# The delta stage's steps in another order, and key sums by a column of ones

## The chip, the cores and the metric

The kernel is one program that runs on all 8 cores of a Trainium2 chip (two dies of four cores). Each core does the whole of the sequence-wide work and its own eighth of the output positions. The metric is the device time of the slowest core in microseconds. A matmul in float32 shows in the trace as two TensorE records, each with its own weight load.

## The reference, cut to what matters

Two decoder layers: linear attention, cross attention and a ternary feed-forward, then gated delta attention, retention and a gene feed-forward, each followed by a layer norm. The change touches the first and the fourth.

```
# linear attention, per batch (16 heads of 32)
Q, K = relu(proj(q)) * decay, relu(proj(k)) * decay;  V = proj(v)
KV = einsum('bhnd,bhne->bhde', K, V);  Ksum = K.sum(axis=2)
out = einsum('bhnd,bhde->bhne', Q, KV) / (einsum('bhnd,bhd->bhn', Q, Ksum) + eps)

# gated delta attention (16 heads of 128, 4 batches, 512 positions)
q, k, v = split(silu(causal_conv4(x @ W_qkv)));  q = l2norm(q) / sqrt(128);  k = l2norm(k)
beta = sigmoid(x @ W_b);  g = -exp(A_log) * softplus(x @ W_a + dt_bias)
for t:  S = S * exp(g_t);  delta = (v_t - k_t S) * beta_t
        S = S + outer(k_t, delta);  o_t = q_t S
o = rmsnorm(o * silu(x @ W_z)) * norm_weight @ W_out
```

## The kernel before, in words

**Linear attention** (`linear_attention`, lines 79 to 331) runs over 4 batches. TensorE projects queries, keys and values (4 x 4 matmuls of 512 columns each), then forms the key-value sums (L190: 16 matmuls of 128x128 into bank 4) and the key sums (L195: 16 matmuls of the same keys against a square of ones, into bank 5, so that each sum stands in all 128 columns). VectorE masks both by head (L306), TensorE multiplies the queries by both (L202, L203), VectorE divides (L311, L313), TensorE projects the outputs (L220).

**The delta stage** (`delta_attention`, from L1114) treats the recurrence in chunks of 128 positions (C = 4 per sequence). A *pair* i is one head and two batches (s = 0, 1); there are PAIRS = 32 pairs, two to a head h. A pair goes through four stages:

- *projection* (`project`, L1398): keys (n = 0) and values (n = 1) into project_bank[s], 4 matmuls of 512 columns each. ACT puts the first tap (`tap`, L1653), DVE adds the other three (`conv_taps`, L1911), ACT takes a tanh (`tanh`, L1659), DVE ends the silu (`silu`, L1919). Keys are turned (`turn_k`), copied and squared by ACT (`turned_k`), and multiplied by themselves (`gram`); DVE scales that to n_t (`scaled_gram`, L1942). Values are turned too (`turn_v`, `turned_v`).
- *solve*: for every head, once both its pairs have their n_t, SP writes the 32x32 diagonal blocks to memory (`grams_of`, L1296), reads them back one block to a partition (`blocks_of`, L1305), POOL inverts all of them by 31 rank-one steps (`solve`, L1842 and L1846), SP writes the inverses out (`inverses_of`, L1313) and reads them into `u_both` (`inverse_of`, L1323). Around it POOL makes the decay products (`decays`, L1824) and gates finished outputs (`gated_output`, L1855).
- *inversion* of pair n: DVE transposes the solved blocks (`turned_inverse`, L1954), then two doublings, each PE, ACT, PE, DVE: `off_left(5)`, `off_both(5)`, `double5`, `off_left(6)`, `off_both(6)`, `double6` (L1462, L1701, L1474/L1478, L1965/L1967, L1980/L1982). The decay matrix comes from `decays` on PE (L1445) and `expo` on ACT; `decayed_left` and `double6` multiply by it. `queries` (L1488) and `end_invert` (L1989) make p_t.
- *scan* of pair r: over the four chunks `weigh` (PE, L1499), `weighted` (ACT, L1708/L1711), `grow` (PE, L1505), `carry` (DVE, L2019/L2021), `recall` (PE, L1511), `remain` (DVE, L2013), then `outputs` (PE, L1519/L1521), `from_state` (ACT, L1740), `output` (DVE, L2027, the step named "o").

Every engine runs its own list of these steps in the order in which it is written out, iteration by iteration: `for it in range(PAIRS + SOLVED + 1)` with a = it, n = it - 3, r = it - 4. Iteration it projects pair a, inverts pair n and scans pair r (and, before, begins the scan of n). Semaphores (`Steps`) hold a step back until what it needs is done; a step that waits holds back everything behind it on its engine. SP's list is `for it in range(PAIRS + 3)`. In even iterations PE also projects the head's own queries (`own_queries`, L1528; `tap_q`, `taps_q` L1995, `query_ends`, `query_squares`, `silu_q`), in odd ones the gate z (`own_gates`, L1538, from a packed copy x_t_own of the core's own positions, into invert_bank[0]; `tanh_z`, `gates` L2007), and the query norms (`norms`, L1431, `query_norms`, L1924). own_queries writes project_bank[0], so the first projection of the next iteration waits for taps_q.

The order of PE before, in one iteration (P(s,n,..) are projection steps, 16 in all):

```
P(0,0,0..3) recall2(r) off_left5(n) P(1,0,0 1) weigh2(r) off_both5(n) turn_v(a-1,1) P(1,0,2 3)
grow2(r) off_left6(n) turn_k(a,0) P(0,1,0) recall3(r) P(0,1,1) off_both6(n) weigh3(r) gram(a,0)
P(0,1,2 3) queries(n) outputs(r) turn_k(a,1) P(1,1,0) weigh0(n) P(1,1,1) norms decays(it-2,0)
grow0(n) gram(a,1) P(1,1,2) recall1(n) P(1,1,3) decays(it-2,1) weigh1(n) turn_v(a,0) own_q|own_z grow1(n)
```

Of the kernel before, what the change touches and what calls it, by code (L numbers as in the profile page):

```python
# [22 lines left out]
ALU = mybir.AluOpType  # L23
# [55 lines left out]
def linear_attention(nc, A, x_tok, squares, columns, psum):  # L79
# [7 lines left out]
    with ExitStack() as ctx:  # L87
# [9 lines left out]
        k_lin, k_tok, v_tok = (sb(n, [P, TPB, D]) for n in ("k_lin", "k_tok", "v_tok"))  # L97
# [14 lines left out]
        pe_did = Steps(sem("pe_did"), each("q", KT)[1:] + each("k", TPB) + each("v", TPB) + ["kv", "ksum"]  # L112
                       + each("ratio", KT) + each("y", TPB))
        act_did = Steps(sem("act_did"), each("q_relu", KT)[1:] + each("k_relu", TPB) + each("z_eps", KT) + each("std", TPB))
        pool_did = Steps(sem("pool_did"), each("q_decay", KT) + each("x_bias", TPB))
        dve_did = Steps(sem("dve_did"), each("k_lin", TPB) + each("v_lin", TPB) + ["kv", "ksum"]
# [23 lines left out]
        def _(pe):  # L140
# [16 lines left out]
            for b in range(0, B):  # L157
# [29 lines left out]
                pe.wait_ge(*dve_did.now(b, f"v_lin{TPB - 1}"))  # L187
                for j in range(KT):
# [17 lines left out]
                pe.wait_ge(*dve_did.now(b, "ksum"))  # L206
# [64 lines left out]
        def _(pool):  # L271
            pool.sem_inc(*pool_did.start())
# [15 lines left out]
        def _(dve):  # L288
            dve.sem_inc(*dve_did.start())
            dve.wait_ge(rows_in, 96)  # L290
            for b in range(0, B):
# [5 lines left out]
                for j in range(TPB):  # L297
                    dve.wait_ge(*pe_did.now(b, f"v{j}"))
                    dve.tensor_tensor(v_tok[:, j, :], psum[j][:, :], b_v[:, :], ALU.add) \
                        .then_inc(*dve_did.step(f"v_lin{j}"))  # L300
# [3 lines left out]
                for name, dst, bank in (("kv", kv, 4), ("ksum", ksum, 5)):  # L304
                    dve.wait_ge(*pe_did.now(b, name))
                    dve.tensor_tensor(dst[:, :, :], psum[bank][:, :].rearrange("p (j e) -> p j e", e=P),  # L306
                                      squares[:, C_HEADS, :].unsqueeze(1).to_broadcast([P, KT, P]), ALU.mult) \
                        .then_inc(*dve_did.step(name))
# [807 lines left out]
def delta_attention(nc, A, x_tok, x_own, squares, columns, psum, later):  # L1116
# [12 lines left out]
    KEYS, TOKENS, GRAMS, SCALES, HEADS = 5, 4, 3, 8, 3  # L1129
    SOLVED = 3  # L1130
    with ExitStack() as outer:
# [9 lines left out]
        with ExitStack() as ctx:  # L1141
# [15 lines left out]
            x_t_own = sb("x_t_own", [P, KT, OWN_TILES * P])  # L1157
# [3 lines left out]
            k_tok, v_tok = ([sb(f"{n}{d}", [P, S, C, P]) for d in range(TOKENS)] for n in ("k_tok", "v_tok"))  # L1161
# [59 lines left out]
            pool_pre = Steps(sem("pool_pre"), ["zero0", "zero1", "zero_t", "x_t_own"])  # L1221
# [45 lines left out]
            def _(sp):  # L1267
# [82 lines left out]
            def _(pe):  # L1350
# [36 lines left out]
                def project(i, s, n, steps):  # L1387

                    h, b = at(i, s)
                    for c in steps:  # L1390
                        if c == 0 and n == 0:
                            pe.wait_ge(w_in[h % 2], 16 * (h // 2 + 1))
                            pe.wait_ge(*dve_project[s].now(i - 1, "tap_v3"))
                            if s == 0:
                                pe.wait_ge(*dve_query.now((i + 1) // 2 - 1, "tap3"))
# [39 lines left out]
                def decays(i, s):  # L1435
# [5 lines left out]
                    else:  # L1441
                        pe.wait_ge(*dve_invert[1].now(i - 1, "p_t"))

                        pe.wait_ge(*dve_norm_q.now(min(i + 1, PAIRS - 1) // 2, "sums"))
# [1343 lines left out]
```

## Time and profile before

| | |
|---|---|
| timed runs | 2591.54 and 2635.15 us, median 2613.35 |
| the profiled execution | 2568.46 us; slowest core's span 2566.9 us (cores: 2555.7 to 2566.9) |
| TensorE clock granted, mean | 0.88 of full speed |
| PE busy | 1945.6 us, 76% |
| DVE busy | 1407.2 us, 55% |
| ACT busy | 1104.3 us, 43% |
| POOL busy | 873.2 us, 34% |
| linear attention | from the start to about 290 us |
| delta stage | about 905 to 2392 us |

Busy time is what an engine's instructions took; it is an average over stages with different limits. The idle time in front of a group of instructions, with what ended it, tells more, and so does the order in time of one iteration. A wait for several semaphores is put down to the one that came last.

### The profile page before, as it was taken

The page shows a single profiled execution, that of the slowest core. Times are in us where ns is not written, and L with a number is a line of the kernel's source. Part 1 is how long each engine was busy: PE and PEld are TensorE (multiplying, and loading weights), DVE is VectorE, ACT ScalarE, POOL GpSimd, SP SyncE. Part 2 cuts the span into 40 slices and gives each one's busy share as a digit, 9 for nine tenths or more (in the row PEclk, how much of TensorE's full clock was granted, in tenths as well). Part 3 has the DMA queues.
Part 4 walks back from the last instruction along what each step waited for, and adds up shares of the span by engine and source line. Part 5 has one row for each costly group of instructions (what it writes and reads, how often), then busy time and mean ns, then how long its engine had stood idle before and what let it go on. Part 6 is the DMA issues. An engine that isn't in the chain of part 4 may idle for free. (4 is left out here: it accounts for less than half of the span.)

```text
span 2566.9 us, 41408 instructions; the slowest of 8 cores (2555.7 to 2566.9 us)
## 1 busy us (share of the span) xinstructions
PE 1945.6 (76%) x11614; PEld 1175.4 (46%) x11622; DVE 1407.2 (55%) x2902; ACT 1104.3 (43%) x2644; POOL 873.2 (34%) x1240
## 2 busy tenths in 40 slices
PE   6999878885566567777977797779777977785784
PEld 3444434332333244444644465446444644554462
DVE  0444456674677645455655565557555655652225
ACT  1111057564666544344544454445445544541201
POOL 1111011111655513346434643464346335632000
PEclk9999989887777788888988998899889988975787
DMA  6000051000000010101110111011101010002610
GB/s 186 17 17 0 1 173 42 26 30 16 1 1 1 1 46 25 32 11 32 28 32 12 32 28 32 12 32 28 32 11 32 26 33 11 13 14 74 191 44 8
DMA packets 107597, 88.68 MB, mean 35 GB/s; under 512 B 76912, under 2 KB 86256, under 8 KB 104048
## 3 DMA queue, kind: packets, MB, share of 16 engines
q1 hardware_dynamic: 105648, 76.32, 11.0%
q10 hardware_dynamic: 1728, 9.71, 1.2%
q8 instruction: 102, 1.67, 0.3%
q14 instruction: 119, 0.97, 0.1%
HBM read 76.55 MB, written 8.91 MB: 33 GB/s over the span
## 5 line engine op out<-in xcount | busy, mean ns | idle before, releaser
L1398 PE MATMUL bank<-da_x_t,da_weights 128*128 128x512 f32 x1024 | 533.4, 638 | 34.9 <-DVE da_conv_q L1995 33.5
L1842 POOL TENSOR_TENSOR da_outer_product<-da_blocks_in,da_blocks_inv 64x31 f32<-64x31 f32 (+15 forms) x496 | 262.0, 528 | 178.6 <-DMA da_blocks_in<-da_grams 108.6
L1846 POOL TENSOR_TENSOR da_blocks_inv<-da_blocks_inv,da_outer_product 64x31 f32<-64x31 f32 (+15 forms) x496 | 274.3, 553 | 72.0 <-POOL da_outer_product L1842 1.3
L1398 PEld LDWEIGHTS bank<-da_x_t,da_weights 128*128 128x128 f32 x1024 | 182.3, 203 | 153.5 <-issue 151.9
L1462 PE MATMUL bank<-da_t,x_tok 32*32 32x32 f32 (+1 forms) x1536 | 74.8, 221 | 229.1 <-DVE da_t L1954 229.1
L1462 PEld LDWEIGHTS bank<-da_t,x_tok 32*32 32x32 f32 (+1 forms) x1536 | 66.9, 133 | 239.2 <-issue 234.1
L1954 DVE STREAM_TRANSPOSE da_t<-da_u 32x256 f32<-32x256 f32 x96 | 41.6, 433 | 243.0 <-DMA da_u<-da_inverses 242.1
L1701 ACT ACTIVATE da_y<-bank 32x128 f32<-32x128 f32 (+1 forms) x192 | 58.5, 305 | 267.3 <-PE bank L1462 263.3
L1855 POOL TENSOR_TENSOR x_tok<-x_tok,da_z_gate 128x128 f32<-128x128 f32 x32 | 14.5, 453 | 449.9 <-DVE x_tok L2027 449.6
L1911 DVE SCALAR_TENSOR_TENSOR da_v_feat<-bank,da_taps,da_v_feat 128x511 f32<-128x511 f32 (+2 forms) x192 | 143.4, 747 | 26.1 <-ACT da_v_feat L1653 11.6
L1911 DVE SCALAR_TENSOR_TENSOR da_k_feat<-bank,da_taps,da_k_feat 128x511 f32<-128x511 f32 (+2 forms) x192 | 143.6, 748 | 25.6 <-ACT da_k_feat L1653 11.1
L849 PE MATMUL bank<-w_tern,tf_xq_t 128*128 128x352 bf16 x512 | 107.2, 372 | 36.6 <-DVE tf_h L1035 36.6
L526 ACT ACTIVATE xa_probs<-bank,xa_neg_max 128x512 f32<-128x512 f32 x128 | 86.9, 684 | 81.7 <-DVE xa_neg_max L610 81.7
L610 DVE TENSOR_REDUCE xa_neg_max<-bank 128x1 f32<-128x512 f32 x128 | 82.3, 685 | 67.5 <-PE bank L447 67.5
L1824 POOL TENSOR_TENSOR da_gm<-squares,da_g_log 128x512 f32<-128x512 f32 x64 | 66.3, 1047 | 129.7 <-PE bank L1447 120.2
L457 PE MATMUL bank<-squares,xa_probs 128*128 128x128 f32 x512 | 73.9, 288 | 38.1 <-DVE xa_probs_t L622 31.0
L1708 ACT ACTIVATE da_rest<-bank,da_scales 128x128 f32<-128x128 f32 x192 | 63.6, 365 | 86.9 <-PE bank L1499 85.2
L457 PEld LDWEIGHTS bank<-squares,xa_probs 128*128 128x128 f32 x512 | 57.6, 146 | 93.8 <-issue 93.8
L426 POOL TENSOR_TENSOR x_tok<-x_tok,xa_mixed 128x512 f32<-128x512 f32 x16 | 20.3, 1268 | 233.4 <-DVE xa_mixed L631 233.4
L810 POOL TENSOR_SCALAR tf_h<-tf_h 128x1408 f32<-128x1408 f32 x16 | 79.0, 4936 | 52.9 <-ACT tf_h L942 52.3
L280 POOL TENSOR_TENSOR la_q_t<-la_q_relu,la_decay_row 128x512 f32<-128x512 f32 x16 | 20.9, 1314 | 217.1 <-ACT la_q_relu L241 103.7
L1653 ACT ACTIVATE da_v_feat<-bank,da_taps 128x512 f32<-128x512 f32 x64 | 43.9, 687 | 116.1 <-PE bank L1398 116.1
(343 smaller groups left out, 4427.6 us busy)
## 6 DMA issues: line engine op xcount, KB each, us to landing
da_weights<-qkvz_dram SPq DMA_DIRECT2D x16, 1024.0 KB, 6.1
raw<-gate_t_dram ACTq DMA_DIRECT2D x4, 1408.0 KB, 16.1
la_x_t<-x_t_dram SPq DMA_DIRECT2D x4, 1024.0 KB, 11.5
x_tok<-x_dram SPq DMA_DIRECT2D x1, 4096.0 KB, 27.1
xa_ctx_tok<-ctx_dram SPq DMA_DIRECT2D x16, 256.0 KB, 2.9
xa_ctx_t<-ctx_tiles_dram SPq DMA_DIRECT2D x16, 256.0 KB, 2.7
da_grams<-x_tok SPq DMA_DIRECT2D x128, 32.0 KB, 1.6
da_blocks_in<-da_grams SPq DMA_DIRECT2D x16, 256.0 KB, 3.5
```

The lines of the kernel that those rows point to most:

```text
L457: mm = pe.transpose(turn_bank[g][:, j * P:(j + 1) * P], probs[t % 2][:, g, j, n * P:(n + 1) * P], ident)
L526: act.activation(probs[t % 2][:, g, j, :], score_bank(j, g)[:, :], ACT.Exp, bias=neg_max[t % 2][:, j, g:g + 1], accum_out=total[t % 2][:, ...
L610: dve.tensor_reduce(neg_max[t % 2][:, j, g:g + 1], score_bank(j, g)[:, :], AX.X, ALU.max, negate=True) \
L810: pool.tensor_scalar(h[i % 2][s][:, :], h[i % 2][s][:, :], ROUND - 128.0, ROUND + 127.0, ALU.max, ALU.min) \
L849: mm = pe.matmul(psum[k % 2 * 2 + up][:, 0:CHUNK], xq_t[s][:, c, :], gate_w(c, up, k), start=c == 0, stop=c == KT - 1)
L1398: mm = pe.matmul(project_bank[s][:, :], weights[h % 2][:, c, K + n, :], x_t[:, c, b, :], start=c == 0, stop=c == KT - 1)
L1462: mm = pe.matmul(out[right, c * z:(c + 1) * z], n_t(i, s)[left, c, right], t_[left, s, c, 0:z], start=True, stop=True)
L1708: act.activation(rest[s][:, :], second[s], ACT.Copy, scale=gain(i, s, c, 1)) \
L1824: pool.tensor_tensor(gm[s][:, :, :], squares[:, C_UPTO, :].unsqueeze(1).to_broadcast([P, C, P]), wide(chunks_of(i, s, g_log), P), ALU.mult ...
L1842: pool.tensor_tensor(product, blocks_in[:, 0:j, j:j + 1].to_broadcast(shape), blocks_inv[:, j:j + 1, j:Z0].to_broadcast(shape), ALU.mult) \
L1846: pool.tensor_tensor(blocks_inv[:, 0:j, j:Z0], blocks_inv[:, 0:j, j:Z0], product, ALU.subtract) \
L1911: dve.scalar_tensor_tensor(conv[:, k:SEQ], project_bank[s][:, 0:SEQ - k], taps[:, h, (K + n) * TAPS + 3 - k:(K + n) * TAPS + 4 - k], conv[ ...
```

## The change

In the delta stage every engine's list is written anew. Pair n's inversion moves from the first half of iteration n + 3 (and its scan's first two chunks from the second half) to the second half; the scan of a pair now takes all of the following iteration, from weigh(0) at its head to outputs at its end. queries, norms and outputs go to the end of the iteration; decays of pair n, with their gm and expo, move from iteration n + 2 to the middle of n + 3, and POOL makes those of pair 2h behind the solve instead of ahead of it. Gating on POOL and the squares of outputs come an iteration later. own_gates is taken straight from x_t, in two halves of 64 rows, into project_bank[0]; the packed copy goes. k_tok has 5 buffers, n_t 4, v_tok still 4. In linear attention v_tok gets a 129th column of ones per block of 128, so that the key-value matmuls give the key sum as a column; the 64 matmuls against the square of ones go, and VectorE masks in two halves.

```
@@ linear attention, PE
-                        mm = pe.matmul(psum[4][:, j * P:(j + 1) * P], k_tok[:, c, j * P:(j + 1) * P],
-                                       v_tok[:, c, j * P:(j + 1) * P], start=c == 0, stop=c == TPB - 1)
-                mm.then_inc(*pe_did.step("kv"))
-                for j in range(KT):
-                    for c in range(TPB):
-                        mm = pe.matmul(psum[5][:, j * P:(j + 1) * P], k_tok[:, c, j * P:(j + 1) * P],
-                                       squares[:, C_ONES, :], start=c == 0, stop=c == TPB - 1)
-                mm.then_inc(*pe_did.step("ksum"))
+                        mm = pe.matmul(psum[4 + j // 2][:, j % 2 * (P + 1):(j % 2 + 1) * (P + 1)], k_tok[:, c, j * P:(j + 1) * P],
+                                       v_tok[:, c, j, :], start=c == 0, stop=c == TPB - 1)
+                    if j % 2:
+                        mm.then_inc(*pe_did.step(f"kv{j // 2}"))
...
@@ linear attention, DVE
+                for n in range(KT // 2):
+                    dve.wait_ge(*pe_did.now(b, f"kv{n}"))
+                    both = psum[4 + n][:, 0:2 * (P + 1)].rearrange("p (j e) -> p j e", e=P + 1)
+                    for name, dst, src in (("kv", kv, both[:, :, 0:P]), ("ksum", ksum, both[:, :, P:P + 1].to_broadcast([P, 2, P]))):
+                        dve.tensor_tensor(dst[:, 2 * n:2 * n + 2, :], src,
+                                          squares[:, C_HEADS, :].unsqueeze(1).to_broadcast([P, 2, P]), ALU.mult) \
...
@@ delta stage, SP
-                for it in range(PAIRS + 3):
+                for it in range(PAIRS + 2):
                     if it % 2 == 0 and 2 <= it // 2 + 1 < H:
                         weights_of(it // 2 + 1)
-                    if it % 2 == 1 and has(it - 2):
-                        inverse_of(it - 2)
+                    if it % 2 == 1 and has(it - 3):
+                        inverses_of(it // 2 - 1)
+                        inverse_of(it - 3)
                     if has(it):
                         grams_of(it)
                     if it % 2 == 1 and has(it):
                         blocks_of(it // 2)
-                    if it % 2 == 0 and has(it - 2):
-                        inverses_of(it // 2 - 1)
+                    if it % 2 == 1 and has(it - 2):
                         inverse_of(it - 2)
...
@@ own_gates, PE
-                    pe.wait_ge(*dve_invert[0].now(2 * h + 1 - SOLVED, "u_decay"))
+                    pe.wait_ge(*dve_project[0].now(2 * h + 1, "tap_v3"))
                     for t in range(OWN_TILES):
                         for c in range(KT):
-                            mm = pe.matmul(invert_bank[0][:, t * P:(t + 1) * P], x_t_own[:, c, t * P:(t + 1) * P],
-                                           weights[h % 2][:, c, Z, :], start=c == 0, stop=c == KT - 1)
+                            for k in range(S):
+                                mm = pe.matmul(project_bank[0][own_rows(k), t * P:(t + 1) * P], x_t[:, c, t * S + k, SEQ - OWN:SEQ],
+                                               weights[h % 2][:, c, Z, :], start=c == 0, stop=c == KT - 1)
...
@@ POOL
                 for h in range(H):
+                    solve(h)
                     decays(2 * h)
-                    solve(h)
-                    if h >= 1:
-                        gated_output(2 * h - 2)
+                    for i in (2 * h - 3, 2 * h - 2):
+                        if has(i):
+                            gated_output(i)
                     decays(2 * h + 1)
-                    if h >= 1:
-                        gated_output(2 * h - 1)
```

The new lists of PE, ACT and DVE, written like the one above (`if has(..)` left out; s runs over both halves where no half is named):

```
PE  weigh0(r) P(0,0,0 1) turn_v(a-1,1) grow0(r) P(0,0,2 3) recall1(r) P(1,0,0 1) weigh1(r) P(1,0,2 3) grow1(r)
    turn_k(a,0) recall2(r) P(0,1,0 1) decays(n,0) gram(a,0) weigh2(r) off_left5(n) P(0,1,2 3) grow2(r)
    turn_k(a,1) off_both5(n) decays(n,1) P(1,1,0 1) recall3(r) gram(a,1) off_left6(n) weigh3(r) P(1,1,2 3)
    off_both6(n) turn_v(a,0) own_q|own_z outputs(r) queries(n) norms(odd)
ACT weighted0(r) turned_v(a-1,1) tap,tanh(0,k) weighted1(r) tap(1,k) turned_k(0) tanh(1,k) expo(n,0) weighted2(r)
    off_left5(n) tap(0,v) turned_k(1) tanh(0,v) expo(n,1) roots off_left6(n) weighted3(r) tap(1,v) turned_v(a,0)
    tap_q|tanh_z tanh(1,v) from_state(r) query_ends query_squares squared_output(r-2)
DVE carry0(r) remain1(r) taps,silu(0,k) carry1(r) taps(1,k) remain2(r) turned_inverse(n) silu(1,k) scaled_gram(0)
    carry2(r) taps(0,v) double5(n) remain3(r) scaled_gram(1) silu(0,v) decayed_left(n) taps(1,v) double6(n)
    taps_q|gates output(r) silu(1,v) end_invert(n) silu_q|query_norms
```

The first projection of an iteration now waits for z_gate or for tap3 of the queries, whichever the iteration before had.

## Rows read from the trace of the kernel before

**Rows 1.** The page's first part: busy us (share of the span), instructions.

```profile
PE 1945.6 (76%) x11614; PEld 1175.4 (46%) x11622; DVE 1407.2 (55%) x2902; ACT 1104.3 (43%) x2644; POOL 873.2 (34%) x1240
```

**Rows 2.** The page's costliest groups: busy, mean ns | idle before, releaser.

```profile
L1954 DVE STREAM_TRANSPOSE da_t<-da_u 32x256 f32<-32x256 f32 x96 | 41.6, 433 | 243.0 <-DMA da_u<-da_inverses 242.1
```

**Rows 3.** Waits, all engines, 1150 to 2250 us: us, times, longest.

```profile
PE bank L1462 <- DVE da_t L1954: 157.9, 12, 14.8
...
PE bank L1499 <- DVE x_tok L2027: 34.6, 26, 1.7
...
PE bank L1398 <- DVE da_conv_q L1995: 26.5, 13, 2.0
```

**Rows 4.** Timeline of SP's queue: start, us, instruction.

```profile
1071.54 1.78 SPq L1296 DMA_DIRECT2D da_grams<-x_tok  x4
...
1502.25 1.79 SPq L1296 DMA_DIRECT2D da_grams<-x_tok  x4
...
1551.93 0.46 SPq L1313 DMA_DIRECT2D da_inverses<-da_blocks_inv  x1
...
1587.70 1.79 SPq L1296 DMA_DIRECT2D da_grams<-x_tok  x4
...
2280.19 1.78 SPq L1296 DMA_DIRECT2D da_grams<-x_tok  x4
...
2328.67 0.45 SPq L1313 DMA_DIRECT2D da_inverses<-da_blocks_inv  x1
```

**Rows 5.** Timeline of PE, one head, and one record of another; [idle before].

```profile
1506.77 3.60 PE L1398 MATMUL bank<-da_x_t,da_weights 128*128 128x512 f32 x8
...
1542.96 5.37 PE L1398 MATMUL bank<-da_x_t,da_weights 128*128 128x512 f32 x8 [2.04 <-DVE da_conv_q L1995]
...
1560.15 1.32 PE L1462 MATMUL bank<-da_t,x_tok 32*32 32x32 f32 x32 [11.38 <-DVE da_t L1954]
...
1561.40 3.33 PE L1398 MATMUL bank<-da_x_t,da_weights 128*128 128x512 f32 x4
...
1591.98 0.59 PE L1398 MATMUL bank<-da_x_t,da_weights 128*128 128x512 f32 x1
...
1801.53 3.67 PE L1398 MATMUL bank<-da_x_t,da_weights 128*128 128x512 f32 x8 [2.04 <-DVE da_conv_q L1995]
```

**Rows 6.** Timeline of DVE in the same head.

```profile
1507.13 0.42 DVE L2007 SCALAR_TENSOR_TENSOR da_z_gate<-da_z_gate,bank 128x256 f32<-128x256 f32 x1 [0.88 <-ACT da_z_gate L1733]
...
1524.85 0.42 DVE L1982 TENSOR_TENSOR da_u<-bank,da_d_t 64x256 f32<-64x256 f32 x1
...
1529.74 0.60 DVE L2027 TENSOR_TENSOR x_tok<-bank,da_o_state 64x128 f32<-64x128 f32 x2
...
1537.55 2.44 DVE L1911 SCALAR_TENSOR_TENSOR da_v_feat<-bank,da_taps,da_v_feat 128x511 f32<-128x511 f32 x3
...
1541.15 1.66 DVE L1995 SCALAR_TENSOR_TENSOR da_conv_q<-bank,da_taps,da_conv_q 128x256 f32<-128x256 f32 x3 [1.17 <-ACT da_conv_q L1716]
```

**Rows 7.** Timeline of POOL and DVE during a solve; page, POOL's decay products.

```profile
1522.45 0.69 DVE L1919 SCALAR_TENSOR_TENSOR da_k_feat<-da_half_tanh,da_k_feat 128x512 f32<-128x512 f32 x1
...
1522.53 1.10 POOL L1846 TENSOR_TENSOR da_blocks_inv<-da_blocks_inv,da_outer_product 64x231 f32<-64x231 f32 x1
...
1539.28 0.63 POOL L1846 TENSOR_TENSOR da_blocks_inv<-da_blocks_inv,da_outer_product 64x231 f32<-64x231 f32 x1
...
L1824 POOL TENSOR_TENSOR da_gm<-squares,da_g_log 128x512 f32<-128x512 f32 x64 | 66.3, 1047 | 129.7 <-PE bank L1447 120.2
```

**Rows 8.** PE timeline: matmuls with 64 columns, and own_gates.

```profile
1526.35 0.45 PE L1519 MATMUL bank<-da_delta,da_p_t 128*64 128x128 f32 x4
...
1589.75 1.95 PE L1538 MATMUL bank<-da_weights,da_x_t_own 128*128 128x128 f32 x16
```

**Rows 9.** Groups by line, linear attention, 0 to 300 us.

```profile
L195 PE MATMUL bank<-squares,la_k_tok 128*128 128x128 f32 x128 | 14.9, 275 | 0.0
...
L306 DVE TENSOR_TENSOR la_ksum<-bank,squares 128x512 f32<-128x512 f32 x4 | 2.8, 692 | 11.5 <-PE bank L195 11.5
```

More of the change, by code:

```diff
@@ L271, in _ @@
         def _(pool):
-            pool.sem_inc(*pool_did.start())
+            for e in (pool_did, pool_first):
+                pool.sem_inc(*e.start())
+            pool.memset(v_tok[:, :, :, P:P + 1], 1.0).then_inc(*pool_first.step("ones"))
             pool.wait_ge(rows_in, 96)
@@ L1557, in _ @@
                         pe.wait_ge(own_decay_in, 16 * B)
-                    products(0, 0, 0, 1, 2, 3)
+                    scan(r, weigh, 0)
+                    products(0, 0, 0, 1)
+                    if has(a - 1):
+                        turn_v(a - 1, 1)
+                    scan(r, grow, 0)
+                    products(0, 0, 2, 3)
                     if it == 0:
@@ L1561, in _ @@
                         pe.wait_ge(*act_pre.now(0, "end"))
-                    scan(r, recall, 2)
-                    scan(n, off_left, 5)
+                    scan(r, recall, 1)
                     products(1, 0, 0, 1)
-                    scan(r, weigh, 2)
-                    scan(n, off_both, 5)
-                    if has(a - 1):
-                        turn_v(a - 1, 1)
+                    scan(r, weigh, 1)
                     products(1, 0, 2, 3)
-                    scan(r, grow, 2)
@@ L1571, in _ @@
-                    scan(n, off_left, 6)
+                    scan(r, grow, 1)
                     if has(a):
                         turn_k(a, 0)
-                    products(0, 1, 0)
-                    scan(r, recall, 3)
-                    products(0, 1, 1)
-                    scan(n, off_both, 6)
-                    scan(r, weigh, 3)
+                    scan(r, recall, 2)
+                    products(0, 1, 0, 1)
+                    if has(n):
+                        decays(n, 0)
@@ L1579, in _ @@
                     if has(a):
                         gram(a, 0)
+                    scan(r, weigh, 2)
+                    scan(n, off_left, 5)
                     products(0, 1, 2, 3)
-                    if has(n):
-                        queries(n)
-                    scan(r, outputs)
+                    scan(r, grow, 2)
                     if has(a):
                         turn_k(a, 1)
-                    products(1, 1, 0)
-                    scan(n, weigh, 0)
-                    products(1, 1, 1)
@@ L1590, in _ @@
-                    if has(a) and a % 2 == 1:
-                        norms(a // 2)
-                    if has(it - 2):
-                        decays(it - 2, 0)
-                    scan(n, grow, 0)
+                    scan(n, off_both, 5)
+                    if has(n):
+                        decays(n, 1)
+                    products(1, 1, 0, 1)
+                    scan(r, recall, 3)
                     if has(a):
                         gram(a, 1)
-                    products(1, 1, 2)
@@ L1598, in _ @@
-                    scan(n, recall, 1)
-                    products(1, 1, 3)
-                    if has(it - 2):
-                        decays(it - 2, 1)
-                    scan(n, weigh, 1)
+                    scan(n, off_left, 6)
+                    scan(r, weigh, 3)
+                    products(1, 1, 2, 3)
+                    scan(n, off_both, 6)
                     if has(a):
@@ L1608, in _ @@
                             own_gates(a // 2)
-                    scan(n, grow, 1)
+                    scan(r, outputs)
+                    if has(n):
+                        queries(n)
+                    if has(a) and a % 2 == 1:
+                        norms(a // 2)
             @block.scalar
@@ L1762, in _ @@
                         act.wait_ge(own_decay_in, 16 * B)
-                    if has(a):
-                        tap(a, 0, 0, "k")
-                    scan(n, off_left, 5)
-                    scan(r, weighted, 2)
-                    if has(a):
-                        tanh(a, 0, 0, "k")
+                    scan(r, weighted, 0)
                     if has(a - 1):
```

139 lines of the change are left out of this document (66 added, 73 removed).

## The prediction, made before the change was run

> **What bounds the kernel now.** I read the page's busy shares first: TensorE (PE) is the busiest engine, with 76% of the span [rows 1]; a quarter of the time it does nothing, and the question is where. The idle columns of the costliest groups put it in the delta stage: L1954, the transposes at the head of an inversion, had 243.0 us of idle time ahead of them, 242.1 of it ended by the DMA that brings the solved blocks [rows 2]. The table of waits over the steady part (1150 to 2250 us) shows the same on PE: L1462, the first matmuls of the inversion, 157.9 us in 12 waits, against 34.6 in 26 for the scan's output and 26.5 in 13 for the query taps [rows 3]. Once per head, that is every second iteration, everything stands still for 13.2 us.
>
> The DMA queue says why. The second gram of a head goes out at 1502.25; POOL's solve is done when the inverses go out at 1551.93 [rows 4]; PE begins the inversion at 1560.15 [rows 5]. This loop, gram to inversion, takes 57.9 us, and the old order covers it with the end of iteration 2h+1, all of 2h+2, and the first projections of 2h+3.
>
> PE's own timeline gives a head without the stall [rows 5]. A float32 matmul is two records there, so a group of projections (four matmuls) is 8 records. The even iteration runs from 1506.77 to 1542.96, 36.2 us, with 4.0 of small waits (2.04 for the taps, 1.3 for the output [rows 3], 0.3 twice), so 32.2 of work. The odd one runs from there to 1591.98, 49.0 us: 11.4 wait for the transposes, and the clock is at half beside it: 8 records in 5.37 where another head has 3.67, 4 in 3.33 where that pace gives 1.83, 32 small ones in 1.32 where half would do 0.9: 3.6 us. That leaves 34.0, of which 1.7 small waits: 32.3 of work. A head without the stall is 70.2 us; the real period, from the odd gram of head 1 (1071.54) to that of head 15 (2280.19), is 1208.65/14 = 86.3 us [rows 4].
>
> **Part 1, the solve's loop.** turned_inverse and off_left(5) go behind ten of the sixteen projections of iteration 2h+3. Adding up PE's new order (a projection 0.86; estimates from the starts in that timeline: 0.5 for a scan or turn step, 1.1 decays, 0.9 gram), off_left(5) stands 16.6 us into an iteration and the second half's n_t at 27. Only the 10.4 us between them lie outside the loop, so it alone would allow a head in 57.9 + 10.4 = 68.3 us. That is below 70.2: the stall goes, with little to spare. SP's queue: inverses_of(h) and inverse_of(2h) stand behind the gram of 2h+2 and ahead of that of 2h+3, both far off in time; inverse_of(2h+1), which waits for a late weigh(3), goes out behind the blocks, and behind it are only the weights, due an iteration later: nothing. POOL: decays(2h) behind the solve are 2 x 1.05 us [rows 7], while the inverses take 8.2 to PE: hidden. The gated outputs come half an iteration later, with three z_gate buffers to cover it: nothing.
>
> **Part 2, what is late next: the end of an iteration.** Behind its last two projections PE has off_both(6) 1.2, turn_v 0.4, own queries 1.8, outputs 0.7, queries 0.5: 4.6 us. Then weigh(0) waits for DVE's output, which stands behind ACT's tap (about 1.0 with its hand-over), conv taps 2.44, double6 4 x 0.42, taps_q 1.66 and half of output, 0.3 [rows 6], hand-overs 0.3: 7.4 us. PE idles 2.8. In odd iterations gates (0.42) stand for taps_q, but norms wait for p_t behind output, silu 0.69 and two short products: about 2.7. In the middle, ACT's weighted(1) is queued behind tanh of the first key half, which waits for DVE's conv taps: grow(1) and recall(2) pay 0.9 + 0.6. In even iterations query_squares on ACT waits for silu_q and holds the next weighted(0) for 0.5.
> Even: 32.2 + 1.5 + 2.8 = 36.5. Odd: 32.3 + 0.3 (own_gates) + 1.5 + 2.7 + 0.5 = 37.3. Head: 73.8.
> Clock: after the 2.04 us wait, PE ran the next 8 records at half clock (5.37 for 3.67 us) in 3 of 13 heads [rows 5]. With 2.8 us at both boundaries I take every second one: 2 x 0.5 x 1.7 = 1.7. **Head: 75.5 us**, 10.8 less than now.
>
> own_gates doubles its 16 records, each on half the columns. Bounds: 0 (two 64-column halves overlap: L1519's four records are through in 0.45) and 1.95, the 16 of now again [rows 8]; 0.3, since L1519 has the new shape. Its old wait for u_decay is not in [rows 3]: nothing. The x_t_own copy on POOL stood ahead of a wait for g_log: nothing.
>
> **Part 3, ends of the stage.** Iteration 3 waits for solve 0 anyway. From there the old order needs 27.6 us to the second gram, as in the head shown (1560.15 to 1587.70 [rows 4, 5]), the new one 10.4 of work, some at half clock: 13. Gain 14. At the drain, solve 15 takes 48.5 us (2280.19 to 2328.67) in both, then the same serial chain of three pairs: nothing, bounds -3 and +6 us (one decay and one chunk more in series).
>
> **Part 4, key sums by a column of ones.** The 64 matmuls of L195 (128 records, 14.9 us, no idle before them) go [rows 9]; L190's get 129 columns for 128: +0.1. DVE does four products of 128x256 (0.42 each, as L2007) for two of 128x512 (0.69) [rows 6, 9]; behind the last matmul stand two, 0.84, for one: +0.15 in each of four batches. Gain 14, PE being that stage's bound.
>
> **Sum.** 14 heads x 10.8 = 151, + 14 + 14 = 179 us. The profiled execution took 2568.46 us; the timed ones 2591.54 and 2635.15 (median 2613.35), 0.9% and 2.6% more. 2568.5 - 179 = 2389.5; with 1.35% for how timed runs stand to a profiled one, **2422 us**.
>
> **Rivals.**
> A. As above, heads of 74 to 78 us: 2385 to 2460. 55%.
> B. The solve grows and stays the bound. POOL's 64x231 subtraction took 1.10 us when it met DVE's silu (both operands in SBUF) and 0.63 beside the conv taps (one in PSUM) [rows 7]. In the old order DVE stands still during the end of the solve; now it never does. Two more such collisions are 1 us, ten are 5: a head of 68.3 + 5 and 2 to 5 of waits that no longer overlap, 75 to 79: 2425 to 2480. Against: solve 15, beside a mostly idle DVE, is only 1.2 us shorter than the one shown. 11%.
> The Trainium skill (SBUF — State Buffer, Who interferes with whom) calls the port pair that VectorE and GpSimd share an exclusive lock: who starts first holds it for the whole instruction and the other fully blocks. The two durations agree; by that rule a meeting costs at most the DVE operation's own 0.69 us.
> C. The boundary costs no more than the small waits of now: heads of 70 to 73: 2340 to 2385. The 2.04 and 1.33 us that smaller queues cost today speak against. 13%.
> D. Waits add up in the middle: the scan's seven DVE hops stand behind conv groups of 2.44 us. At 1.0 us more on half of them, and half clock behind each: heads of 80 to 84, gain 60 to 115: 2485 to 2540. 11%.
> No change: the same with heads of 84 to 88, the stall handed back at the boundaries. 6%.
> E. Slower. The place is the boundary, DVE's serial tail behind the last projections; it decides from a head of 86.3 + 28/14 = 88.3 us on, when weigh(0) waits 10 us for "o" instead of 2.8. With a head of 92: +52 us, 2666. For: the scan's output is now the last thing of an iteration and the next one begins with it; against: the tail's parts add up to 7.4, of which 4.6 are covered. 4%.
>
> **How the numbers follow.** A measurement of this kernel can tell about 2% from no change, 52 us. A to D lie below 2561: faster 0.90; same 0.06; slower 0.04. Range: 2345 (nearly all of C) to 2510 (B, half of D).
>
> **What would show it.** L1462's wait for da_t under 2 us a head (else B, with a solve over 47 us). Odd grams 75 us apart (C: 71, D: 82). PE's wait at weigh(0) for the scan's output 2 to 3 us, some 30 times, few stretches at half clock. PE busy 15 us lower in the first stage, and that stage 14 shorter. The forecast is wrong if ACT or DVE holds PE by over 2 us in the middle of an iteration.

## The result and the profile after

The changed kernel takes 2406.8 us, the one before 2568.2 (medians of 11 and 10 runs): a ratio of 0.936, with a 95% interval of 0.933 to 0.938. The forecast was 2422 us. Some executions of every kernel here run slower, with one die at a lower granted clock, and no comparison below uses them. The profiled execution has a span of 2405.2 us against 2566.9. The page:

```profile
PE 1949.6 (81%) x11750; PEld 1160.4 (48%) x11750; DVE 1450.6 (60%) x2910; ACT 1106.4 (46%) x2644; POOL 870.4 (36%) x1240
...
PEclk9999989987777879999999999999999999996796
```

PE's busy time is what it was [rows 1], although 64 matmuls are gone from the first stage: what they freed, slower matmuls took up in the delta stage. DVE is 43 us busier for the same work. Both are explained below.

SP's queue (start, us, instruction), with the second grams of heads 1, 9 and 15, and the solves of heads 9 and 15:

```profile
1033.22 1.78 SPq L1298 DMA_DIRECT2D da_grams<-x_tok  x4
...
1655.61 1.78 SPq L1298 DMA_DIRECT2D da_grams<-x_tok  x4
...
1704.91 0.45 SPq L1315 DMA_DIRECT2D da_inverses<-da_blocks_inv  x1
1707.93 1.78 SPq L1325 DMA_DIRECT2D da_u<-da_inverses  x4
...
2126.31 1.78 SPq L1298 DMA_DIRECT2D da_grams<-x_tok  x4
...
2174.97 0.45 SPq L1315 DMA_DIRECT2D da_inverses<-da_blocks_inv  x1
```

Odd grams are (2126.31 - 1033.22) / 14 = 78.1 us apart on this core and 77.7 in the mean of the eight, where they were 86.3 [rows 4]. The 161.7 us between the spans of the two slowest cores are: 20.0 ahead of the delta stage (its first transfer at 913.8 before, 893.8 now; 15.7 in the mean of the eight cores), 18.3 from there to the gram of pair 3, 14 x 8.25 = 115.5 in the steady part, 7.2 from the last gram to the first weight transfer of the stage behind, and 0.6 after that.

PE's three largest waits in the steady part (1100 to 2100 us; us in sum, times, longest):

```profile
PE bank L1433 <- DVE da_p_t L1979: 48.4, 13, 3.8
...
PE bank L1499 <- DVE x_tok L2017: 36.1, 13, 3.0
...
PE bank L1505 <- ACT da_rest L1706: 19.7, 36, 2.8
```

L1462's 157.9 us for da_t [rows 3] is gone. What is late now is the end of an iteration: the norms wait for p_t in odd ones (3.7 us each), weigh(0) for the scan's output in even ones (2.8). PE's timeline at one odd and one even boundary, and a group of projections in mid-iteration:

```profile
1665.97 0.99 PE L1433 MATMUL bank<-squares,da_square_q 128*128 128x1 f32 x4 [3.80 <-DVE da_p_t L1979]
1666.82 1.20 PE L1499 MATMUL bank<-da_v_tok,da_u 128*128 128x128 f32 x4
1667.81 3.62 PE L1400 MATMUL bank<-da_x_t,da_weights 128*128 128x512 f32 x4
...
1704.77 0.80 PE L1499 MATMUL bank<-da_v_tok,da_u 128*128 128x128 f32 x4 [2.90 <-DVE x_tok L2017]
1705.45 3.03 PE L1400 MATMUL bank<-da_x_t,da_weights 128*128 128x512 f32 x4
...
1718.85 1.88 PE L1400 MATMUL bank<-da_x_t,da_weights 128*128 128x512 f32 x4
```

Four records of projections take 1.88 us at 2.4 GHz, but 3.62 and 3.03 behind the boundaries: the clock is at 1.2 GHz there. That follows every odd boundary of the steady part and nine of thirteen even ones.

**What the waits don't show.** This is the timeline of POOL, DVE, ACT and PE as the solve of a head ends (rows of the other steps left out):

```profile
1470.05 0.24 POOL L1837 TENSOR_TENSOR da_blocks_inv<-da_blocks_inv,da_outer_product 64x31 f32<-64x31 f32 x1
1470.12 3.29 DVE L1991 SCALAR_TENSOR_TENSOR da_q_own<-da_q_own,da_conv_q 128x256 f32<-128x256 f32 x1
1470.25 2.04 POOL L1815 TENSOR_TENSOR da_gm<-squares,da_g_log 128x512 f32<-128x512 f32 x2
1472.26 0.86 POOL L1846 TENSOR_TENSOR x_tok<-x_tok,da_z_gate 128x128 f32<-128x128 f32 x2
1473.55 0.42 ACT L1726 ACTIVATE da_square_q<-da_q_own 128x256 f32<-128x256 f32 x1 [4.41 <-DVE da_q_own L1991]
...
1474.29 0.63 ACT L1706 ACTIVATE da_rest<-bank,da_scales 128x128 f32<-128x128 f32 x2
1474.80 1.19 PE L1505 MATMUL bank<-da_rest,da_k_tok 128*128 128x128 f32 x4 [2.78 <-ACT da_rest L1706]
```

A product of 0.42 us takes DVE 3.29. Behind the solve POOL has four instructions queued, none of which has to wait: two gm and two gated outputs (2.04 + 0.86 us). DVE's instruction, with both operands in SBUF, ends only when they are through. ACT's squares wait 4.41 us for it, weighted(0) is queued behind them, and PE waits 2.78 us, then runs L1505 in 1.19 us where it takes 0.72 at other times. In other heads the victim is the silu of v (3.12 us for 0.69). Between 1100 and 2000 us such a hold is in every head of this core: 11 of them. The head shown is the worst one: in the ten others PE waits 0.7 to 1.2 us at L1505.

### The profile page after: what moved, and what is told of

Its sections match the earlier page's. It is cut to its first block and busy times, and to the rows that moved or that the text cites. A ratio compares the mean times of both kernels' runs of the same rounds, so it can differ in the third digit from the quotient of the medians.

```text
span 2405.2 us, 41633 instructions; the slowest of 8 cores (2395.1 to 2405.2 us)
## 1 busy us (share of the span) xinstructions
PE 1949.6 (81%) x11750; PEld 1160.4 (48%) x11750; DVE 1450.6 (60%) x2910; ACT 1106.4 (46%) x2644; POOL 870.4 (36%) x1240
## 5 line engine op out<-in xcount | busy, mean ns | idle before, releaser
L1400 PEld LDWEIGHTS bank<-da_x_t,da_weights 128*128 128x128 f32 x1024 | 188.6, 204 | 161.6 <-issue 159.4
L1901 DVE SCALAR_TENSOR_TENSOR da_k_feat<-bank,da_taps,da_k_feat 128x511 f32<-128x511 f32 (+2 forms) x192 | 143.5, 747 | 27.6 <-ACT da_k_feat L1651 13.6
L852 PE MATMUL bank<-w_tern,tf_xq_t 128*128 128x352 bf16 x512 | 107.0, 372 | 36.7 <-DVE tf_h L1038 36.6
L1686 ACT ACTIVATE da_v_tok<-bank,da_root 128x128 f32<-128x128 f32 x256 | 73.2, 371 | 94.0 <-PE bank L1425 94.0
L852 PEld LDWEIGHTS bank<-w_tern,tf_xq_t 128*128 128x128 bf16 x512 | 54.5, 112 | 85.1 <-issue 51.7
L2003 DVE SCALAR_TENSOR_TENSOR da_rhs<-bank,da_neg_decay,da_v_tok 128x128 f32<-128x128 f32 x192 | 59.3, 346 | 59.7 <-PE bank L1511 58.0
L450 PE MATMUL bank<-xa_ctx_tok,xa_x_scaled 64*128 64x512 f32 x256 | 81.3, 718 | 15.4 <-DMA xa_ctx_tok<-ctx_dram 12.2
L1505 PEld LDWEIGHTS bank<-da_rest,da_k_tok 128*128 128x128 f32 x384 | 60.9, 212 | 63.8 <-issue 63.4
L1505 PE MATMUL bank<-da_rest,da_k_tok 128*128 128x128 f32 x384 | 71.2, 313 | 22.8 <-ACT da_rest L1706 22.7
```

Source lines behind the costliest of these rows:

```text
L450: mm = pe.matmul(score_bank(j, g)[:, :], x_scaled[t % 2][rows, j * P:(j + 1) * P], ctx_tok[t % 2][rows, :], start=True, stop=True)
L852: mm = pe.matmul(psum[k % 2 * 2 + up][:, 0:CHUNK], xq_t[s][:, c, :], gate_w(c, up, k), start=c == 0, stop=c == KT - 1)
L1400: mm = pe.matmul(project_bank[s][:, :], weights[h % 2][:, c, K + n, :], x_t[:, c, b, :], start=c == 0, stop=c == KT - 1)
L1505: pe.matmul(first[s], k_tok[i % TOKENS][:, s, c, :], rest[s][:, :], start=True, stop=True) \
L1686: did = act.activation(v_tok[i % VALUES][:, s, c, :], turn_bank[:, c * P:(c + 1) * P], ACT.Copy, scale=root[i % 2][:, s, c:c + 1])
L1901: dve.scalar_tensor_tensor(conv[:, k:SEQ], project_bank[s][:, 0:SEQ - k], taps[:, h, (K + n) * TAPS + 3 - k:(K + n) * TAPS + 4 - k], conv[ ...
```

## The experiments

"Head" is the time between odd grams on SP's queue, from head 1 to head 15, in the mean of the eight cores. Unless another is named, edits are to the changed kernel.

**1. The first stage alone.** The kernel before, with only the column of ones.

> The kernel before with linear attention's part of the change alone. My sum: the 64 matmuls of L195 leave (14.9 us), 0.15 us comes back at four places: 14 us less, ratio 0.9945. Rival (the saving is covered, because VectorE's masks and divisions set the pace of that stage): 0 to 3 us, ratio 0.999 or more. Second rival, from the two traces, where the delta stage's first transfer comes 20.0 us earlier (913.78 to 893.78): ratio 0.992.

Measured: 0.992 (0.991 to 0.994), 19 us against the kernel before beside it (2575 us there, 2568 in the first runs); the spans of the profiled executions differ by 14.5. In the mean of the cores the first transfer of the next stage, cross attention, comes 10.1 us sooner in its trace, and 13.6 in that of the changed kernel, where the groups of the first stage read (0 to 300 us):

```profile
L192 PE MATMUL bank<-la_v_tok,la_k_tok 128*128 128x129 f32 x128 | 15.2, 277 | 4.2 <-DVE la_v_tok L299 4.2
...
L200 PE MATMUL bank<-la_q_t,la_kv 128*128 128x512 f32 x32 | 17.9, 642 | 8.5 <-DVE la_ksum L309 4.5 <-DVE la_out_t L316 3.6
```

The 14.9 us of L195 [rows 9] are gone, and L192 takes 15.2 us with 129 columns, as long as with 128. Why run 1 shows 10.1 us here and the changed kernel 13.6, I could not place.

**2, 3, 4. A longer solve in the old and the new order.** 8 or 16 more clears of blocks_inv (8.5 or 17 us a head), once the blocks are there; they are work that nobody needs.

```
+                    pool.wait_ge(blocks_in_did, 16 * (h + 1))
+                    for k in range(8):          # 16 in run 4
+                        pool.memset(blocks_inv[:, :, :], 0.0).then_inc(*pool_solve.step(f"again{k}"))
+                        pool.wait_ge(*pool_solve.now(h, f"again{k}"))
```

> The kernel before, with eight more clears of blocks_inv (0.95 us each and about 0.15 between) in every solve, behind the arrival of the blocks. If the solve's loop sets the head in the old order, all of it shows: 16 x 8.8 = 141 us, ratio 1.05 to 1.06. If the 13 us stall had another cause (SP's queue, a buffer), the ratio is 1.00 to 1.02.

Before: 1.053 (1.050 to 1.055). The head grows from 86.3 to 94.8 us, by all that the solve grew.

> The changed kernel with the same eight clears. In its trace the inverses of an even pair have landed about 9.4 us before the transposes begin (issue ended 1709.7, 2.1 to land, transposes 1721.2). Theory: 8.8 us more stay hidden in 14 heads and show at the first and the last solve only, 18 us: ratio to the kernel before 0.942. Rival B of the prediction (the solve is still the bound, the head is 78 us for that reason): 141 us, ratio 0.990.

Changed: 0.949 (0.947 to 0.952), from two executions; the span is 36 us over that of the changed kernel. The head grows by 1.0 us only (15 in all), the start and the last solve, which nothing covers, by 8.3 each; 4 us are left over.

> The changed kernel with sixteen clears, 17.6 us a solve. Theory: 9.4 us are hidden in each of 14 heads, 8 us show, and both ends pay in full: 14 x 8 + 35 = 147 us, ratio 0.993. If the slack is smaller than the trace shows, up to 280 us, ratio 1.045; if SP's or POOL's queue had more slack than that, 35 us, ratio 0.949.

Changed, 17 us longer: 2585 us in the one execution that can be compared, against 2575 of the kernel before beside it; that is too little for a ratio. The head is 88.1 us. PE now waits for POOL's gm, made behind the solve, and for da_t (1100 to 2000 us), and runs at half clock behind these waits:

```profile
PE bank L1447 <- POOL da_gm L1815: 45.0, 10, 6.1
...
PE bank L1462 <- DVE da_t L1947: 33.2, 10, 3.9
...
1657.22 1.32 PE L1462 MATMUL bank<-da_t,x_tok 32*32 32x32 f32 x32 [3.85 <-DVE da_t L1947]
1658.48 3.78 PE L1400 MATMUL bank<-da_x_t,da_weights 128*128 128x512 f32 x4
```

So 88.1 - 17 = 71.1 us is an upper bound for what the loop allows. Its parts, in the mean of the cores, say more: from the odd gram to the inverses' way out 49.7 us in the changed kernel, from there to L1462 8.2 where PE waits for it (here and in the kernel before), from L1462 to the next odd gram 13.0 here and 10.6 in the changed kernel. 49.7 + 8.2 + 10.6 = 68.5. The old order is bound by the solve and the new one is not; its slack is 77.7 - 68.5, some 9 us a head.

**5. The changed kernel once more**, beside the runs that follow.

> The changed kernel once more, to stand beside the next three on the same chip: ratio to the kernel before 0.933 to 0.938.

0.936 (0.933 to 0.939), head 77.7 us.

**6. The root ahead of tanh.** Each change between the root and tanh loads a table into ACT, 1.28 us. With the root behind tanh, the load back came to stand at the boundary, behind own_gates in odd iterations; this edit puts it into mid-iteration.

```
                         turned_k(a, 1)
+                        roots(a)
                         tanh(a, 0, 1, "v")
...
-                    if has(a):
-                        roots(a)
```

> The changed kernel with one step of ACT's list moved: roots(a), which needs the table with the square root, stands ahead of tanh of the first value half instead of behind it and expo, so that the 1.28 us table load back to tanh falls into the middle of the iteration and no longer between own queries or gates and the output. Theory (the load is the larger part of what the boundary costs over my 2.7): in odd iterations 1.3 us come off PE's wait for p_t (3.80 in the trace), in even ones less, as there tap_q comes first; 16 x 1.3 + 16 x 0.5 = 29 us, ratio 0.924. Rival (DVE's own tail sets the boundary: conv taps, double6, gates): nothing in even iterations and 0.3 in odd ones, ratio 0.934. Rival 2 (the load in the middle holds up ACT's yt copies of the inversion): slower than the changed kernel, 0.94 or more.

0.925 (0.923 to 0.926), head 74.8: the ratio is the expected one. ACT's timeline, changed kernel:

```profile
1661.24 1.28 ACT L1731 ACT_TABLE_LOAD   x1 [0.69 <-PE bank L1538]
```

and this one, where both loads now lie in mid-iteration:

```profile
1666.46 1.28 ACT L1678 ACT_TABLE_LOAD   x1
...
1668.08 1.28 ACT L1657 ACT_TABLE_LOAD   x1
```

PE's wait for p_t falls from 3.7 to 2.8 us (33.5 us in 12). That is 0.9 a head, and the head fell by 2.9. The rest I had put down to the clock; the table below says otherwise.

**7. The norms an iteration later.** PE's norms and DVE's query_norms go behind grow(1) and carry(1) of the next iteration, away from the boundary.

```
                     scan(r, grow, 1)
+                    if has(a - 1) and a % 2 == 0:
+                        norms(a // 2 - 1)
...
-                    if has(a) and a % 2 == 1:
-                        norms(a // 2)
```

> The changed kernel with norms on PE and query_norms on VectorE moved from the end of the odd iteration to the next iteration, behind grow(1) and carry(1). PE then waits at weigh(0) for the scan's output instead of at norms for p_t, which comes 1.6 us later (output ends 1664.5, p_t 1665.7), and 0.5 to 1.0 of norms itself leaves the boundary. Theory: 1.6 + 0.5 = 2 us in each of 16 odd iterations and part of the half-clock stretch behind it, 32 to 50 us, ratio 0.917 to 0.924. Rival (DVE is what limits the iteration, and PE only waits for it somewhere else): under 10 us, ratio 0.932 or more.

0.910 (0.908 to 0.912), head 72.3: 66 us less than run 5, where 32 to 50 were expected. The table below shows that no hold meets this boundary any more. PE's waits, 1100 to 2000 us:

```profile
PE bank L1499 <- DVE x_tok L2017: 57.3, 25, 3.1
PE bank L1505 <- ACT da_rest L1706: 6.8, 25, 0.6
```

**8. Idle time filled.** Five more matmuls of 256 columns behind queries(n), into a bank that is free by then: work that nobody needs, in the place of waiting.

```
+                        pe.wait_ge(*dve_invert[0].now(n, "u_decay"))
+                        for _ in range(5):
+                            pe.matmul(invert_bank[0][:, 0:256], ident, squares[:, 0:2, :].rearrange("p a n -> p (a n)"),
+                                      start=True, stop=True)
```

> The changed kernel with five extra float32 matmuls of 256 columns on PE (0.43 us each at full clock, results unused, into the inversion's bank once u_decay is read) in the idle time at the end of each of 32 iterations. If the half clock behind the boundary is what the idle time costs, the stretch behind it (norms 0.99, weigh 1.20, four projection records 3.62, turn 1.01 where full clock gives 0.50, 0.61, 1.88, 0.60) gets its 3.3 us back in most odd and 1.5 in the even iterations: 40 to 70 us less, ratio 0.91 to 0.92. If the clock does not follow the idle time, or the projections' pace does not matter, the ratio is 0.935; if the extra matmuls are in the way, 0.94 and more.

0.922 (0.919 to 0.925), head 74.3: 36 us less than run 5, just short of the 40 to 70 expected. The row of windows (us; busy us and instructions of PE, PEld, DVE, ACT, POOL; granted clock, DMA share, GB/s) of the changed kernel:

```profile
1000.00:2000.00 1000.00, 886.14 (x6458) 577.05 (x6457) 680.69 (x1457) 531.43 (x1485) 506.82 (x900) 0.93 0.12 29
```

and with the extra matmuls:

```profile
1000.00:2000.00 1000.00, 943.78 (x7011) 629.06 (x7010) 698.25 (x1520) 553.27 (x1544) 530.27 (x930) 0.97 0.12 29
```

The granted clock rises from 0.93 to 0.97. More work, less time; how much of it is the clock's is in the table below.

**9, 10. Half a solve in the old and the new order.** Every second elimination step is left out, so that the inverses are not those of the reference; all else runs as it was.

```
-                    for j in range(Z0 - 1, 0, -1):
+                    for j in range(Z0 - 1, 0, -2):
...
-                            pool.wait_ge(*pool_solve.now(h, f"row{j + 1}"))
+                            pool.wait_ge(*pool_solve.now(h, f"row{j + 2}"))
```

> The kernel before with every second of the 31 steps of POOL's solve left out (so the inverses are not the right ones), which takes about 21 us out of the solve's loop; everything else is as it was. My prediction says that a head of the old order is 70.2 us without the stall: the 13.2 us wait and the half clock beside it go, 14 x 16 = 225, and first and last solve are 21 us shorter each: 267 us less, ratio 0.896. Rival (the old order has waits of its own that the stall covers, as the new one has at its boundary): a head of 74 to 78, 160 to 215 us less, ratio 0.915 to 0.938.

Old order: 0.901 (0.898 to 0.905), head 71.1. PE's waits, 1100 to 2000 us:

```profile
PE bank L1499 <- DVE x_tok L2027: 33.2, 25, 1.7
PE bank L1398 <- DVE da_conv_q L1995: 24.4, 12, 2.0
...
PE bank L1462 <- DVE da_t L1954: 0.9, 1, 0.9
```

Here is the old head without its stall, which the prediction had put at 70.2. It is shorter than that of the changed kernel: the new order takes away a stall of 15.2 us and gives back 6.6. With half a solve in both (the next run) it is 4.2.

> The changed kernel with the same steps of the solve left out. Theory: in the 14 middle heads the solve is hidden already (adding 8.5 us cost 1.2 a head), so they gain 0 to 0.5 each, and only the first and the last solve show, 21 us each: 42 to 49 us less than the changed kernel, ratio 0.917 to 0.920. Rival B (the solve still sets the head): a head under 76, ratio 0.90 or less.

New order: 0.912 (0.909 to 0.916), head 75.3. I had expected at most 0.5 us less than the changed kernel's 77.7, since the solve is hidden in it; it is 2.4. DVE's groups say where from, changed kernel (core 0, 1100 to 2000 us; busy, mean ns | idle before):

```profile
L1909 DVE SCALAR_TENSOR_TENSOR da_v_feat<-da_half_tanh,da_v_feat 128x512 f32<-128x512 f32 x46 | 44.7, 971 | 0.9 <-issue 0.2
...
L1991 DVE SCALAR_TENSOR_TENSOR da_q_own<-da_q_own,da_conv_q 128x256 f32<-128x256 f32 x11 | 21.1, 1917 | 0.0
...
L1964 DVE TENSOR_TENSOR da_u<-da_u,da_d_t 128x256 f32<-128x256 f32 x46 | 25.1, 586 | 0.0
...
L1901 DVE SCALAR_TENSOR_TENSOR da_v_feat<-bank,da_taps,da_v_feat 128x511 f32<-128x511 f32 x139 | 104.0, 748 | 34.7 <-ACT da_v_feat L1651 24.9
```

and with half a solve (core 1, the same stretch):

```profile
L1909 DVE SCALAR_TENSOR_TENSOR da_v_feat<-da_half_tanh,da_v_feat 128x512 f32<-128x512 f32 x48 | 33.9, 706 | 0.9 <-issue 0.2
...
L1991 DVE SCALAR_TENSOR_TENSOR da_q_own<-da_q_own,da_conv_q 128x256 f32<-128x256 f32 x12 | 5.0, 415 | 0.0
...
L1964 DVE TENSOR_TENSOR da_u<-da_u,da_d_t 128x256 f32<-128x256 f32 x48 | 18.1, 419 | 0.0
...
L1901 DVE SCALAR_TENSOR_TENSOR da_v_feat<-bank,da_taps,da_v_feat 128x511 f32<-128x511 f32 x141 | 105.6, 749 | 48.9 <-ACT da_v_feat L1651 38.9
```

The silu of v and the query product, with both operands in SBUF, had been stretched; the conv taps, which read a bank, are the same to a nanosecond. With half a solve POOL's four instructions come sooner and meet neither. But half a solve also spares DVE meetings with the solve's own steps: the decay product L1964, which is not at the boundary, took 586 ns and takes 419. So not all of the 2.4 us need be the hold's.

**Heads with and without the hold, in one and the same run.** No run moves only those four instructions. But they hit some heads and miss others, so I sorted the heads of all eight cores (both grams' periods) by whether DVE's silu or query product in them took over 1.8 us:

| run | heads hit | their length, us | length of the others |
|---|---|---|---|
| changed kernel | 187 of 216 | 77.7 to 78.4 | 75.1 to 76.5 |
| half a solve | 0 | | 75.3 to 75.5 |
| 6, root ahead | 14 of 216 | 76.6 to 79.1 | 74.2 to 74.9 |
| 8, filled | 65 of 216 | 76.3 to 77.8 | 73.1 to 73.5 |
| 7, norms later | 0 | | 72.3 to 72.6 |

(Each length is the range over the cores' means; a hold lies in two overlapping periods, one between even and one between odd grams.) On every core that has both kinds, in the changed kernel and in runs 6 and 8, hit heads are longer than the others, by 1.7 to 4.5 us. Not all of that is the hold's. In the changed kernel the half from the odd gram to the even one, which lies ahead of the hold, is already 39.7 us in the 90 heads that are hit and 38.4 in the 14 that are not: where this half is long, the boundary comes late enough to meet the end of the solve (the inverses go out 9.8 us behind the even gram in the heads that are hit, 11.8 in the others). The half with the hold is 38.4 us against 36.7, and PE's waits in it are 4.3 against 3.1. So within one run the hold is worth 1.7 us in a hit head (2.9 and 3.3 in runs 6 and 8, counted in the same way), and run 10 sets 2.4 a head as the most for the changed kernel.

Run 6 gained 2.9 us. By the table's lengths 2.1 of them are that its boundary seldom meets the hold, and the root's move itself is worth 0.8, about what the wait for p_t lost. In the same way a head of the new order without a hold is 75.4 us (run 10), 73.3 with idle time filled, 72.3 with the norms elsewhere. Two reservations: in run 3, where the burst comes 8.5 us later, it holds the silu of a key half in mid-iteration instead, and the heads it hits are no longer than the others (78.6 and 79.1), so a cost is shown only for a hold at the boundary (and run 3's heads are partly set by the solve: PE waits for da_t in 6 of 11 on the core read); and no run moves POOL's four instructions by themselves, which would be the direct test.

**11, 12. What the runs point to.** Root and norms as in 6 and 7, and the last products of the turn's values ahead of off_left(6) and weigh(3), with ACT's tap for them moved likewise, so that the serial tail begins sooner.

```
+                    products(1, 1, 2, 3)
                     scan(n, off_left, 6)
                     scan(r, weigh, 3)
-                    products(1, 1, 2, 3)
```

> The changed kernel with three moves at the boundary: roots ahead of tanh of the first value half (alone: ratio 0.9245), norms and query_norms into the next iteration (alone: 0.910, head 72.3 us), and the last two projections ahead of off_left(6) and weigh(3), with their tap on ACT ahead of the inversion's copies, so that VectorE's tail starts 1.7 us earlier. If only PE and the boundary counted: 3 us from roots and 2 from the projections, a head of 67 to 69 us, ratio 0.88 to 0.89. If the solve's loop now sets the head (from the run with sixteen clears, 88.1 us for 17.0 us more, it allows no head under 71.1): head 71 to 71.5, ratio 0.903 to 0.906.

0.899 (0.896 to 0.902), 2309 us where the kernel before took 2566 beside it; head 70.0. A few holds of 2.0 to 2.4 us are left, all on the silu of keys, and heads with them are no longer. The only wait of PE at the boundary (1100 to 2000 us), and then a boundary in its timeline:

```profile
PE bank L1499 <- DVE x_tok L2017: 39.8, 26, 2.7
```

```profile
1680.17 0.86 PE L1499 MATMUL bank<-da_v_tok,da_u 128*128 128x128 f32 x4 [0.77 <-DVE x_tok L2017]
```

The wait is 1.5 us in the mean. It is the fastest kernel here that does the whole solve, 4% below the changed one. I had expected the loop to stop it at 71 us, or a head of 67 to 69. The loop did not stop it: no wait for da_t is left, and 70.0 lies above the 68.5 of run 4's parts.

> The same with every second step of the solve left out, which takes 21 us out of its loop. If that loop sets the head of the three moves at 71: the head falls to what PE and the boundary allow, 67 to 69, with 42 us from the two ends: ratio 0.87 to 0.875. If it does not: the ends alone, 42 us, below the three moves.

With half a solve on top (every second elimination step left out again): 0.876 (0.872 to 0.879), head 68.2. So the solve, hidden as it is and with no hold at the boundary, still costs 1.8 us a head. By what way is not shown; it is a second reason to take run 10's 2.4 us as the most that the hold can be.

## Why the prediction was right, point by point

- **The stall goes: right.** L1462 waits for da_t no more, and runs 2 to 4 show that it was the solve's loop. Its bound was put at 57.9 + 10.4 = 68.3 us, and the parts measured in run 4 and the changed kernel are 57.9 + 10.6. What the prediction does not have is gm: PE meets it ahead of da_t when the solve is longer (run 4), as `decays` was put behind the solve.
- **A head of the old order without the stall, 70.2:** run 9 has 71.1.
- **What is late next: the mechanism and the even boundary right, the odd one too small.** Even: 2.8 us predicted, 2.8 measured. Odd: 2.7 predicted, 3.7 measured. The sum of DVE's tail left out ACT's table load of 1.28 us, which the moved root puts ahead of the output's decay; run 6 moves it, and 0.9 of the wait goes.
- **Mid-iteration: too large.** 0.9 + 0.6 in every iteration were predicted, that is 3.0 a head. Without a hold (run 10) L1505 waits 0.25 to 0.6 us, 0.55 a head. With the hold it is 1.5, the wait of 2.78 us above among them. The way of that wait, query_squares behind silu_q and the next weighted(0) behind both, stands in the prediction at 0.5 a head; what it lacked was that POOL could make silu_q late.
- **The clock: under-sized.** "I take every second one: 2 x 0.5 x 1.7 = 1.7" failed. It is all odd boundaries and most even ones; one odd boundary alone costs 3.62 - 1.88 = 1.7 in its projections and 0.4 in the turn behind them. PE's busy time says the same: 0.886 x 78.1 = 69.2 us a head, where the prediction's work, clock and own gates make 66.5. Run 9 (830.96 us busy in 900) has 0.923 x 71.1 = 65.7 at a granted clock of 0.98, which leaves 3.5 us for the clock and whatever else slows PE in the new order. Filling the idle time gave 75.4 - 73.3 = 2.1 of it back.
- **POOL behind the solve: the step that missed.** "decays(2h) behind the solve are 2 x 1.05 us [rows 7], while the inverses take 8.2 to PE: hidden." They are hidden from PE. With the gated outputs they hold DVE for up to 2.9 us at the boundary, where DVE is what PE waits for. The hold costs at most the 2.4 us between 75.3 and 77.7 (run 10), 14 x 2.4 = 34 us of the 35.5 by which the steady part fell short of 151, and about 1.7 us in 90 of 104 heads, 14 x 0.87 x 1.7 = 21 us, by the halves above. Rival B had this resource, but on the wrong side: it lengthened the solve, and the solve of head 15 is 48.7 us, as before (48.5).
- The Trainium skill (SBUF — State Buffer, Who interferes with whom) says that a DVE instruction with two SBUF inputs contends with a GpSimd (POOL) instruction that reads SBUF, and that whoever issues first keeps the shared ports for its whole instruction. The direction agrees. The length in this trace is that of four instructions, not one: 3.29 us for one that needs 0.42.
- **Its signs.** No wait for da_t, and PE waits at nearly every boundary, 2 to 4 us: as it said. The grams are 78 us apart for 75, and the stretches at half clock are not few. It called itself wrong if ACT or DVE held PE by over 2 us in mid-iteration: that happens once on this core, the 2.78 us at L1505, early in an iteration, by the hold.
- **own_gates: nothing, where 0.3 was taken.** 32 records in 1.97 us, against 1.95 for 16 of double width [rows 8].
- **The start: 18 for 14. The first stage: 13.6 in its trace for 14, and 19 by run 1's ratio. The drain: 7 us sooner where nothing was forecast,** above the bound of 3 to the good. The last solve is as long as it was. Behind it PE's granted clock is 0.65 (2175 to 2231 us), where it was 0.55 (2328 to 2392), and groups of 64x64 matmuls that took 1.97 us take 1.14 to 1.39; how much of the 7 us that is, I did not split.

So heads of 75.5 came out as the length of a head without a hold by errors that cancel: too small a price of the clock, too small an odd boundary, too large a mid-iteration. That is luck. The hold then took 21 to 34 us, and start, drain and what lies ahead of the stage gave back 4, 7 and 6. The measured 2406.8 lies below 2422 also because the prediction added 1.35% for timed runs over a profiled one; the profiled execution (2406.76 us) and the median are the same.

## What to carry to other kernels

Hiding an engine's work from the bottleneck is not enough: look at what it runs back to back while a third engine, which the bottleneck waits for, has both operands in SBUF. In an order written out by hand, count table loads and half-clock stretches at every place where an engine waits, not only at the place that moved. When a bound is taken away, time the rest without it (run 9): it shows what the old order was worth, and here that a better new one was still to be had (run 11).

## What the runs showed of the hardware that was not expected

- DVE was held over four instructions of POOL of which none had to wait: 2.92 to 3.29 us for 0.42, and up to 3.41 for 0.69. The silu of keys, which meets the solve's own steps with their gaps, takes 0.81 us in the mean.
- Five needless matmuls of 256 columns in each iteration, in the place of idle time, raised the granted clock from 0.93 to 0.97, and a head without a hold is 2.1 us shorter with them.
- A table load of ACT took 1.28 us each time, with the next activation at its end.
